# Attention over full-height TensorE matmuls, with a two-bank scan, in an attention and convolution kernel

### What is the reference?

```python
def _L0_conv_ref(x, w1, b1):                       # x (4, 256, 64, 64)
    B, C, H, W = x.shape
    N = H * W                                      # 4096
    xf = x.reshape(B, C, N)
    f = jnp.einsum('kc,bcn->bkn', w1, xf) + b1[None, :, None]   # 16 rows
    energy = jnp.einsum('bkn,bkm->bnm', f, f)
    attention = jax.nn.softmax(energy, axis=-1)
    out = jnp.einsum('bcm,bnm->bcn', xf, attention)
    return x + out.reshape(B, C, H, W) * 0.1

def _L1_conv_ref(x, weights, gamma, beta):         # weights (256, 256, 3, 3)
    a = _binary_act(x)                             # sign(x) in the forward pass
    bw = _binarize_weights(weights)                # mean |w| per output channel * sign(w)
    y = conv(a, bw, stride 1, padding 1)
    mu, var = mean and variance of y over batch, height and width
    return (y - mu) * rsqrt(var + 1e-5) * gamma + beta + x
```

### What does the change do?

Each attention term becomes one matmul over all 128 rows, into one accumulator per channel tile; the copy, the second scaling and the join of the two halves go. The two banks that this frees become a second scan buffer, and the scan's unit grows from 512 columns in one bank to 1,024 in a pair of banks, with one maximum and one sum each. In a group the order on TensorE is now energy, scan, energy, scan, and then the twelve attention matmuls; before, the second scan stood between the two channel tiles. The projection (128 rows by 32 columns) is as it was. Waits and counts of the other functions follow from this.

```diff
-        acc_t = [ps(f"acct_{c}", [128, QC]) for c in range(CT)]
-        accb = ps("accb", [128, CT * QC])
-        acc_b = [accb[:, c * QC:(c + 1) * QC] for c in range(CT)]
-        sc = [scw[:, k * 512:(k + 1) * 512] for k in range(2)]
-        wide = [scw, ee, accb]
+        acc = [ps(f"acc_{c}", [128, QC]) for c in range(CT)]
+        scv = ps("scv", [128, GW])
+        wide = [scv, scw, ee]
...
+        def unit_at(u):
+
+            t, w = divmod(u, G)
+            j, i = divmod(w, QT)
+            return t, 2 * j, i
+
+        def bank_of(u):
+
+            return wide[u % 3] if u < UH else wide[1 - u % 2]
...
-            def scan(v):
-                t, j, i = unit_at(v)
-                if v // 2 >= UH + 1:
-                    pe.wait_ge(bsum_done, unit_count(v - 2))
-                elif v % 2 == 0:
-                    pe.wait_ge(bsum_done, (UH - 1) // 3 * 3 + 1)
-                pe.matmul(sc[v % 2], U[t % 2][S0:S0 + KE, i * 128:(i + 1) * 128],
-                          T[t // CH % 2][S0:S0 + KE, j * 512:(j + 1) * 512], start=True, stop=True).then_inc(s_done, 1)
-
-            def scan_wide(u):
-                t, j, i = unit_at(2 * u)
-                if u >= 3:
-                    pe.wait_ge(bsum_done, u - 2)
-                for k in range(2):
-                    mm = pe.matmul(wide[u % 3][:, k * 512:(k + 1) * 512],
-                                   U[t % 2][S0:S0 + KE, i * 128:(i + 1) * 128],
-                                   T[t // CH % 2][S0:S0 + KE, (j + k) * 512:(j + k + 1) * 512], start=True, stop=True)
-                mm.then_inc(s_done, 1)
-
-            def attend(t, g, c, i, half):
+            def scan(u, k):
+                t, j, i = unit_at(u)
+                return pe.matmul(bank_of(u)[:, k * 512:(k + 1) * 512], U[t % 2][S0:S0 + KE, i * 128:(i + 1) * 128],
+                                 T[t // CH % 2][S0:S0 + KE, (j + k) * 512:(j + k + 1) * 512], start=True, stop=True)
+
+            def attend(t, g, c, i):
                 k, w, p = ((0, xh, Ph), (0, xl, Ph), (1, xh, Ph), (1, xl, Ph), (0, xh, Pl), (1, xh, Pl))[i]
                 s = (t * G + g) % RP
-                rows = slice(half * 64, (half + 1) * 64)
-                to = (acc_t, acc_b)[half][c]
-                return pe.matmul(to[:, :], w[rows, g * GM + k, c * 128:(c + 1) * 128], p[rows, s, k * QC:(k + 1) * QC],
+                return pe.matmul(acc[c][:, :], w[:, g * GM + k, c * 128:(c + 1) * 128], p[:, s, k * QC:(k + 1) * QC],
                                  start=g == 0 and i == 0, stop=g == G - 1 and i == 5)
...
+                    if u >= UH + 1:
+                        pe.wait_ge(bsum_done, u - 1)
+                    elif u >= 3:
+                        pe.wait_ge(bsum_done, u - 2)
+                for k in range(2):
+                    if 0 <= e < NG:
+                        mm = energy(e, k)
+                        if k == 1:
+                            mm.then_inc(e_done, 1)
+                    if u < NG:
+                        mm = scan(u, k)
+                        if k == 1:
+                            mm.then_inc(s_done, 1)
...
                         if g == 0 and t > 0:
-                            pe.wait_ge(top_done, CT * (t - 1) + c + 1)
-                            pe.wait_ge(bot_done, CT * (t - 1) + c + 1)
+                            pe.wait_ge(scaled, CT * (t - 1) + c + 1)
                         if n == 0 and c == 0:
                             pe.wait_ge(fp_done, 2 * FU)
-                            pe.wait_ge(bsum_done, (UH - 3) // 3 * 3 + 3)
                         for i in range(6):
                             if c == 0 and i == 4:
                                 pe.wait_ge(pl_done, n + 1)
-                            bot = attend(t, g, c, i, 1)
-                            top = attend(t, g, c, i, 0)
-                            if i == 5 and c == 0 and g == G - 1:
-                                bot.then_inc(acc_done, 1)
-                                top.then_inc(acc_done, 1)
-                            if i == 5 and c == CT - 1:
-                                bot.then_inc(av_done, 1)
-                                top.then_inc(av_done, 1)
-                    if c == 0 and UH <= u < NG:
-                        scan(2 * u + 1)
+                            mm = attend(t, g, c, i)
+                        if c == 0 and g == G - 1:
+                            mm.then_inc(acc_done, 1)
+                        if c == CT - 1:
+                            mm.then_inc(av_done, 1)
...
-            def block_sum(v, to):
-                t, j, i = unit_at(v)
-                w = j * QT + i
-                act.wait_ge(nmax_done, unit_count(v))
-                nc.scalar.activation(to, to, ACT.Exp, bias=nb[:, t % 2, w:w + 1],
-                                     accum_out=bsum[:, t % 2, w:w + 1]).then_inc(bsum_done, 1)
-
-            def copy_bottom(t, c):
-                if c == 0:
-                    act.wait_ge(acc_done, 2 * (t + 1))
-                else:
-                    act.wait_ge(av_done, 2 * G * (t + 1))
-                if t > 0:
-                    act.wait_ge(x2_done, CT * (t - 1) + c + 1)
-                nc.scalar.copy(tb[:, c, :], acc_b[c][:]).then_inc(bot_done, 1)
+            def block_sum(u):
+                t, g = divmod(u, G)
+                act.wait_ge(nmax_done, u + 1)
+                nc.scalar.activation(bank_of(u)[:], bank_of(u)[:], ACT.Exp, bias=nb[:, t % 2, g:g + 1],
+                                     accum_out=bsum[:, t % 2, g:g + 1]).then_inc(bsum_done, 1)
...
-            def block_max(v, of):
-                t, j, i = unit_at(v)
-                w = j * QT + i
-                dve.wait_ge(s_done, unit_count(v))
-                nc.vector.tensor_reduce(nb[:, t % 2, w:w + 1], of, AX.X, ALU.max,
+            def block_max(u):
+                t, g = divmod(u, G)
+                dve.wait_ge(s_done, u + 1)
+                nc.vector.tensor_reduce(nb[:, t % 2, g:g + 1], bank_of(u)[:], AX.X, ALU.max,
                                         negate=True).then_inc(nmax_done, 1)
...
-            def scale_top(t, c):
+            def scale(t, c):
                 dve.wait_ge(r_in, 16 * (t + 1))
                 if c == 0:
-                    dve.wait_ge(acc_done, 2 * (t + 1))
+                    dve.wait_ge(acc_done, t + 1)
                 else:
-                    dve.wait_ge(av_done, 2 * G * (t + 1))
+                    dve.wait_ge(av_done, G * (t + 1))
                 if t > 0:
-                    dve.wait_ge(joined, CT * (t - 1) + c + 1)
-                nc.vector.tensor_tensor(tc[:, c, :], acc_t[c][:], R[:], ALU.mult).then_inc(top_done, 1)
-
-            def scale_bottom(t, c):
-                dve.wait_ge(r_in, 16 * (t + 1))
-                dve.wait_ge(bot_done, CT * t + c + 1)
-                nc.vector.tensor_tensor(tb[:, c, :], tb[:, c, :], R[:], ALU.mult).then_inc(scaled, 1)
-
-            def join(t, c):
+                    dve.wait_ge(x2_done, CT * (t - 1) + c + 1)
+                nc.vector.tensor_tensor(tb[:, c, :], acc[c][:], R[:], ALU.mult).then_inc(scaled, 1)
+
+            def add_x(t, c):
                 dve.wait_ge(scaled, CT * t + c + 1)
-                dve.wait_ge(top_done, CT * t + c + 1)
-                nc.vector.tensor_tensor(tb[:, c, :], tb[:, c, :], tc[:, c, :], ALU.add).then_inc(joined, 1)
-
-            def add_x(t, c):
-                dve.wait_ge(joined, CT * t + c + 1)
                 dve.wait_ge(xres_in[t % 2], 16 * (t // 2 + 1))
                 nc.vector.tensor_tensor(xres[:, t % 2, c, :], tb[:, c, :], xres[:, t % 2, c, :],
                                         ALU.add).then_inc(x2_done, 1)
 
...
                 if g == 0 and t >= 1:
-                    scale_top(t - 1, 1)
-                if u < UH:
-                    block_max(2 * u, wide[u % 3][:])
-                elif u < NG:
-                    block_max(2 * u, sc[0])
+                    scale(t - 1, 1)
+                if u < NG:
+                    block_max(u)
+                if g == G - 1 and t >= 0:
+                    scale(t, 0)
+                if g == G - 1 and t == NT - 1:
+                    add_x(t, 0)
                 if 0 <= e - 1 < NG:
                     lower(e - 1)
-                if g == G - 1 and 0 <= t < NT - 1:
-                    scale_top(t, 0)
-                if g == G - 1 and t == NT - 1:
-                    finish(0)
-                if UH <= u < NG:
-                    block_max(2 * u + 1, sc[1])
...
-                part = None
                 if t >= 1 and g in part_groups(t):
-                    part = part_groups(t).index(g)
-                if part in (0, 1):
-                    scale_bottom(t - 1, part)
-                if part in (2, 4):
-                    join(t - 1, part // 4)
-                if part in (3, 5):
-                    add_x(t - 1, part // 5)
+                    add_x(t - 1, part_groups(t).index(g))
```

More of the change, by code:

```diff
@@ L31 @@
 GW = GM * QC
-SU = 2 * G
 LAG = 24
```

(114 more changed lines are left out.)

### What did one profiled run look like?

One profiled execution on the slowest core, in us unless ns is written; L12 is line 12 of the kernel. 1 busy time (PEld: TensorE's weight loads), 2 busy tenths in 40 slices (PEclk: granted clock), 3 DMA queues, 4 the chain that ended last, 5 costly groups with the idle time before them and its releaser, 6 DMA issues. The chain is left out here.

```text
span 1948.8 us, 39991 instructions
## 1 busy us (share of the span) xinstructions
PE 1885.5 (97%) x15232; PEld 1643.1 (84%) x15232; DVE 1710.8 (88%) x2373; ACT 1416.6 (73%) x2787; POOL 917.6 (47%) x616
## 2 busy tenths in 40 slices
PE   6899999999999999999999999999999999999992
PEld 2799999999999989999999999999998898874440
DVE  7788888889998888999988888899989898858788
ACT  5777777778877777778777777788777777653335
POOL 5444444444444444444444444444444444259941
PEclk7899999999999999999999999999999999999996
DMA  7111211112211111022112110122111012235019
GB/s 224 32 43 59 63 32 44 32 65 65 67 50 57 56 41 41 31 73 93 58 50 70 32 38 22 39 78 65 32 32 31 32 33 79 100 117 228 1 42 389
DMA packets 57518, 133.37 MB, mean 68 GB/s; under 512 B 9840, under 2 KB 9840, under 8 KB 56432
## 3 DMA queue, kind: packets, MB, share of 16 engines
q1 hardware_dynamic: 57232, 130.71, 20.0%
q10 hardware_dynamic: 96, 0.10, 0.0%
HBM read 84.45 MB, written 33.62 MB: 61 GB/s over the span
## 5 line engine op out<-in xcount | busy, mean ns | idle before, releaser
L836 POOL CAST Ph<-P 128x1024 fp32r<-128x1024 f32 x496 | 733.7, 1479 | 893.9 <-ACT P L547 893.9
L558 ACT ACTIVATE scw<-scw,nb 128x512 f32<-128x512 f32 (+1 forms) x988 | 655.8, 664 | 310.9 <-DVE nb L649 310.5
L649 DVE TENSOR_REDUCE nb<-scw 128x1 f32<-128x512 f32 (+1 forms) x988 | 681.6, 690 | 150.4 <-PE scw L436 144.8
L454 PE MATMUL accb<-Ph,xh 64*128 64x512 f32 x2048 | 806.6, 394 | 1.2 <-ACT tb L568 1.2
L454 PE MATMUL acct<-Ph,xh 64*128 64x512 f32 x2048 | 803.0, 392 | 0.0
L454 PE MATMUL accb<-Ph,xl 64*128 64x512 f32 x2048 | 801.0, 391 | 0.0
L454 PE MATMUL acct<-Ph,xl 64*128 64x512 f32 x2048 | 796.4, 389 | 0.0
L659 DVE TENSOR_TENSOR Pl<-P,Ph 128x1024 fp32r<-128x1024 f32 x512 | 627.0, 1225 | 19.0 <-ACT Ph L552 14.6
L454 PE MATMUL acct<-Pl,xh 64*128 64x512 f32 x2048 | 635.8, 390 | 0.0
L454 PE MATMUL accb<-Pl,xh 64*128 64x512 f32 x2048 | 632.2, 388 | 0.0
L547 ACT ACTIVATE P<-ee 128x1024 f32<-128x1024 f32 x512 | 525.9, 1027 | 70.4 <-PE ee L427 51.5
(11 more groups left out here) (174 smaller groups left out, 1275.0 us busy)
## 6 DMA issues: line engine op xcount, KB each, us to landing
wk<-xt SPq DMA_DIRECT2D x32, 512.0 KB, 4.0
xres<-x SPq DMA_DIRECT2D x32, 512.0 KB, 3.9
x<-xres SPq DMA_DIRECT2D x32, 512.0 KB, 2.7
xr<-x SPq DMA_DIRECT2D x24, 512.0 KB, 8.6
out<-xr SPq DMA_DIRECT2D x24, 512.0 KB, 4.6
R<-rd SPq DMA_DIRECT2D x32, 256.0 KB, 3.2
xn<-x SPq DMA_DIRECT2D x16, 512.0 KB, 12.9
An<-x SPq DMA_DIRECT2D x12, 512.0 KB, 5.2
```

Source lines behind the costliest of these rows:

```text
L454: return pe.matmul(to[:, :], w[rows, g * GM + k, c * 128:(c + 1) * 128], p[rows, s, k * QC:(k + 1) * QC], start=g == 0 and i == 0, stop=g ...
L558: nc.scalar.activation(to, to, ACT.Exp, bias=nb[:, t % 2, w:w + 1], accum_out=bsum[:, t % 2, w:w + 1]).then_inc(bsum_done, 1)
L649: nc.vector.tensor_reduce(nb[:, t % 2, w:w + 1], of, AX.X, ALU.max, negate=True).then_inc(nmax_done, 1)
L836: nc.gpsimd.tensor_copy(Ph[:, e % RP, :], P[:, e % 2, :]).then_inc(ph_done, 1)
```

### How fast was the old version?

| what | value |
|---|---|
| measured time, median of 3 | 1951.3 us |
| span of the profiled execution | 1948.8 us |
| mean granted TensorE clock | 0.981 |
| TensorE matmul busy | 1885.5 us, 97% of the span, 15232 matmuls |
| weight loads busy | 1643.1 us, 84% |
| VectorE busy | 1710.8 us, 88% |
| ScalarE busy | 1416.6 us, 73% |
| GpSimd busy | 917.6 us, 47% |

### What was predicted before the run?

TensorE was taken as the bound: a group's 3.23 us becomes 3.07 to 3.23 us plus 0.54 us for shape changes, 190 to 276 us more over 512 groups; slightly less was taken, giving 2125 us, range 1950 to 2215.

### What happened to the run time?

Change in run time: +9.2%.

The changed kernel takes 2131.84 us (median of 4 runs, 2129.1 to 2133.19) against 1951.78 us before: the ratio is 1.0919, with a 95% interval of 1.0904 to 1.0935. That is 180.1 us more, 0.35 us for each of the 512 groups. The prediction was 2125 us with a range of 1950 to 2215 us.

The account below looks back on a forecast made before the run.

Parts of the forecast that it names:

- The cost of changing shape: TensorE, twice per steady group: tile-shape changes, absent there before, cost 0.54 us and leave a group 0.37 to 0.54 us longer.
- TensorE alone bounds the steady part: Steady stretch: TensorE is busy 399.75 of 400 us, so taking instructions off VectorE and ScalarE is worth nothing by itself.
- The rate of full-row matmuls: Twelve attention matmuls per group: 0.218 to 0.231 us each, 2.61 to 2.77 us together, gaining 0 to 0.16 us a group.
- the lower bound: Full-row attention matmuls at 0.218 us each, taken from the convolution's bf16 matmuls with their weight loads hidden.
- strongest way to a faster kernel: Steady groups: no drain between shapes, full rows at 0.218 us, 0.16 us saved, about 1870 us; faster by over 0.2%: 0.16.
- The price of the shape changes: Two changes per group cost 0.54 us, left from 2.52 us around the projection after taking off scan, projection and attention steps.
- the cheaper one: A change between half and full rows alone may cost less than one also going to 32 columns, so slightly less was taken.
- its own sum of 190 to 276 us: Over 512 groups, 0.37 to 0.54 us more per group makes the kernel 190 to 276 us slower.

### Why was the prediction right?

**The main cause.** The kernel got 180.1 us slower (1951.78 to 2131.84 us) because TensorE changes the shape of the tile it works with twice in each of 512 groups, from 64-row halves to 128 rows and back, and pays 0.20 us each time: the first matmul in the new shape starts 0.32 us behind its predecessor and the second 0.34 us, where steps are 0.23 us otherwise. The kernel before had such changes only around its six projections, which the kernel after has too. A kernel like the one before, with one of its twelve attention terms over 128 rows, took 193.9 us more than before. In the changed kernel with the energies and scans stretched to 128 rows as well (on constant operands, so it no longer computes attention), which leaves no shape change in a group, the steps were an even 0.227 us; its time, 2128.7 us, hardly moved, because energies and scans then no longer run in pairs and take two slots more. The cost of changing shape was the prediction's reason. That its time of 2125 us was only 7 us off is in part luck, as the price below shows.

**TensorE alone bounds the steady part.** This held. The prediction took the wider scan and the missing join, which take instructions off VectorE and ScalarE, to be worth nothing by themselves. With only the attention part of the change, scans still 512 columns wide and the join kept, the kernel took 2134.09 us, and with the whole change 2131.84 us. ScalarE's busy time fell from 2.57 to 2.30 us a group (313.19 us for 122 groups and 255.43 us for 111 in 400 us) and bought nothing.

**The rate of full-row matmuls.** The prediction bounded it between 0.218 us (bf16 matmuls of the convolution) and 0.231 us. It is 0.229 us: nine steps in 2.06 us in the timeline after,

```profile
954.93 0.40 PE L429 MATMUL acc<-Ph,xl 128*128 128x512 f32 x1
...
956.99 0.61 PE L429 MATMUL acc<-Pl,xh 128*128 128x512 f32 x2
```

The half-row pairs were nearly as fast: from energy to energy a group before takes 3.26 us, which is 14 slots of 0.233 us:

```profile
901.90 0.40 PE L427 MATMUL ee<-U,T 50*128 50x512 f32 x1
...
905.16 0.39 PE L427 MATMUL ee<-U,T 50*128 50x512 f32 x1
```

The gain is 12 x 0.004, about 0.05 us a group, and the lower bound with its gain of 0.16 us was out of reach. The prediction's strongest way to a faster kernel, about 1870 us, wanted shapes that follow each other for nothing and full rows at 0.218 us; neither held.

**The price of the shape changes.** Here a term of the sum was mis-sized. The prediction priced two changes at 0.54 us, from the trip of the kernel before to its 128-row, 32-column projection; between half and full rows at 128 columns two cost 0.40 us. Part of the 0.54 us is likely the projection's own: for the last of its four steps 0.21 us was taken off, while the steps of that trip are 0.44 us apart (185.41 to 186.72 is three of them). With 0.44 us off, the trip leaves 0.31 us for two changes, and the same sum would have given 0.15 to 0.31 us a group, an estimate of 77 to 159 us more, all of it below the 180.1 us measured. By this count a change from half to full rows is not the cheaper one, as the prediction supposed when it stepped down from its own sum of 190 to 276 us to 174 us more. Against the measured terms its price is 0.14 us too high, and the gain at the end of the range that it leaned on, 0.16 us, is 0.11 us too high; these nearly cancel, and that is the luck in the 7 us. With the measured terms the sum closes: 0.40 less 0.05 us is 0.35 us a group, 179 us for 512 groups, against 180.1 us.

The Trainium skill, page "TensorEngine Tiling (Array Packing)", section Key Properties, says that changing the tiling mode, and not just the tile, drains the engine. The trace agrees in that no weight load runs ahead across a change (idle 0.35 and 0.36 us before it, released by "issue") and the pair of changes costs 0.40 us. The drain itself it doesn't show: by its rows the last half-row matmul (900.28, 0.39 us) ends 0.07 us after the first full-row one starts (900.60), and such ends are modelled. How much of a change is drain and how much the load that can't be hidden was not separated; the 0.09 us ahead of the first start and 0.11 us behind it are only where the loss shows.

**Where a count was wrong.** With two of the twelve terms of the kernel before over full rows I expected 2340 us, twice the loss of one term, and measured 2466.32 us, 511.9 us more than before. The trace gives a reason, worked out afterwards: besides the changes, a full-row matmul makes both halves meet, and where one half has a matmul more than the other between two such meetings, the other half stands idle for it. Four changes, 0.78 us, and one such slot of 0.23 us make 1.01 us a group, 517 us, against 511.9 us. The single burst with equal pairs in the changed kernel avoids this slot and keeps the changes at two; it isn't the cause of the loss.

### What carries over to other kernels?

Count how often the instruction stream of TensorE changes its tile shape, and price each change from two starts in the trace, since busy time hides it. If small contractions at half height can't be moved out of the loop, splitting the large ones into halves of the same height can be the faster form, as here, even with twice the matmuls and a join at the end; if shapes must mix, keep each shape in one run and give both halves equal numbers of matmuls. Before turning all of such a loop's matmuls into the full-height form, turn one and measure: here a single one cost 193.9 us and all twelve 180.1 us, so it is the mixing that costs and not each full-row matmul.

### What did the runs show that was not expected?

VectorE got slower at the same subtraction (Pl = P - Ph, 128x1024). In the stretch from 800 to 1200 us of the kernel after it took 1913 ns, and the cast of GpSimd 1043 ns (line, shape, count, busy us, mean ns, idle):

```profile
L613 DVE TENSOR_TENSOR Pl<-P,Ph 128x1024 fp32r<-128x1024 f32 x111 | 212.3, 1913 | 0.0
L756 POOL CAST Ph<-P 128x1024 fp32r<-128x1024 f32 x111 | 115.7, 1043 | 287.1 <-ACT P L520 287.1
```

Over the whole of the kernel before they took a mean of 1225 and 1479 ns. The timelines show the two overlapping in either kernel, first of before, then of after:

```profile
950.55 1.21 DVE L659 TENSOR_TENSOR Pl<-P,Ph 128x1024 fp32r<-128x1024 f32 x1
950.98 1.69 POOL L836 CAST Ph<-P 128x1024 fp32r<-128x1024 f32 x1 [1.49 <-ACT P L547]
```

```profile
901.80 1.04 POOL L756 CAST Ph<-P 128x1024 fp32r<-128x1024 f32 x1 [2.57 <-ACT P L520]
901.96 1.95 DVE L613 TENSOR_TENSOR Pl<-P,Ph 128x1024 fp32r<-128x1024 f32 x1
```

In these rows whichever starts first keeps its short time and the other is stretched, and both together take about 2.1 us from first start to last end (950.55 to 952.67, 901.80 to 903.91). That reads like one working after the other, but no run took them apart. It ate more than the wider scan saved VectorE: its busy time rose from 2.99 to 3.32 us a group (364.87 us for 122 groups before, 368.41 us for 111 after, in 400 us), although the maxima of a group fell from two of 0.685 us to one of 1.22 us. It cost no time, as TensorE was still the slower engine, with 3.61 us a group.
